# Cross attention: the second projection pass as two 64-row products shared by both batches, and keys times context as one block of 512 columns

**Trace summary.** The page is one execution under the profiler, slowest core; times in us unless marked ns, Lnnn a source line. Parts: engine busy times, 40 slices in busy tenths (PEclk is TensorE's granted clock), DMA queues, the critical chain, the costliest instruction groups (busy, mean ns, idle before and its releaser), DMA issues. The chain is left out here.

```text
span 1121.7 us, 24292 instructions
## 1 busy us (share of the span) xinstructions
PE 1069.0 (95%) x8672; PEld 793.0 (71%) x8672; DVE 681.7 (61%) x1358; ACT 554.8 (49%) x1147; POOL 427.5 (38%) x412
## 2 busy tenths in 40 slices
PE   5999999999997879999999999999799999999996
PEld 5578678668665657777777777777577777777774
DVE  3553553553555758888888888888635444443533
ACT  4423423423434656777777776776234343434332
POOL 4412412412414435555555555554222222222222
PEclk9999999999998889999999999999899999999999
DMA  7221021021020452222111122210000000000001
GB/s 231 52 56 37 19 56 37 19 56 37 19 47 13 111 188 48 57 63 47 47 47 47 47 48 62 49 47 10 1 1 1 19 19 19 0 19 19 19 1 38
DMA packets 47609, 49.12 MB, mean 44 GB/s; under 512 B 21728, under 2 KB 31712, under 8 KB 47584
## 3 DMA queue, kind: packets, MB, share of 16 engines
q1 hardware_dynamic: 47584, 48.78, 16.7%
HBM read 31.99 MB, written 4.19 MB: 32 GB/s over the span
## 5 line engine op out<-in xcount | busy, mean ns | idle before, releaser
L712 POOL TENSOR_TENSOR e<-e,q_inv 128x512 f32<-128x512 f32 x128 | 131.0, 1045 | 83.8 <-DVE q_inv L876 81.5
L1258 POOL TENSOR_TENSOR h_lo<-h,h_hi 128x256 f16<-128x256 f32 x112 | 75.1, 671 | 222.5 <-ACT h_hi L1291 221.7
L219 POOL TENSOR_TENSOR prob<-prob,neg_max 128x512 f32<-128x512 f32 x64 | 66.5, 1043 | 225.9 <-DVE neg_max L378 225.9
L1379 DVE TENSOR_TENSOR h<-ps_c,gate 128x256 f32<-128x256 f32 x112 | 47.1, 421 | 160.8 <-ACT gate L1287 160.5
L1287 ACT ACTIVATE gate<-ps_c 128x256 f32<-128x256 f32 x112 | 43.0, 384 | 190.8 <-PE ps_c L1452 190.7
L1066 PEld LDWEIGHTS ps_b<-ident,e 128*128 128x128 f32 x1024 | 120.9, 142 | 21.7 <-POOL e L712 1.9
L1066 PE MATMUL ps_b<-ident,e 128*128 128x128 f32 x1024 | 134.6, 275 | 1.4 <-POOL e L712 1.3
L1452 PE MATMUL ps_c<-x2T_hi,wg 128*128 128x256 f16 x448 | 104.9, 274 | 3.3 <-DVEq L1321 3.3
L1452 PE MATMUL ps_c<-x2T_lo,wg 128*128 128x256 f16 x448 | 104.8, 274 | 0.0
L1452 PE MATMUL ps_c<-x2T_hi,wu 128*128 128x256 f16 x448 | 104.7, 274 | 0.0
L1452 PE MATMUL ps_c<-x2T_lo,wu 128*128 128x256 f16 x448 | 104.6, 274 | 0.0
(11 more groups left out here) (171 smaller groups left out, 2451.4 us busy)
## 6 DMA issues: line engine op xcount, KB each, us to landing
c_raw<-in_ctx SPq DMA_DIRECT2D x32, 256.0 KB, 3.9
x_raw<-y SPq DMA_DIRECT2D x64, 128.0 KB, 2.3
xT<-in_xT SPq DMA_DIRECT2D x8, 512.0 KB, 3.5
xb<-in_x SPq DMA_DIRECT2D x8, 512.0 KB, 3.5
k_diag<-kT SPq DMA_DIRECT2D x64, 64.0 KB, 2.4
ctxT<-in_ctxT SPq DMA_DIRECT2D x32, 128.0 KB, 2.4
out<-result SPq DMA_DIRECT2D x8, 512.0 KB, 2.8
wg<-in_wgT SPq DMA_DIRECT2D x1, 1792.0 KB, 8.0
```

Of the source, the lines that this page charges most:

```text
L219: pool.tensor_tensor(scores, scores, neg_max[:, s % 4, :].unsqueeze(2).broadcast_to([P, HC, L]), ALU.add).then_inc(shift_done, 1)
L712: pool.tensor_tensor(es, es, q_inv[:, n, b, :].unsqueeze(2).broadcast_to([P, XH, HW]), ALU.mult)\
L1258: pool.tensor_tensor(h_lo[:, f, :], h[:, f % 2, :], h_hi[:, f, :], ALU.subtract).then_inc(h_ready, 1)
```

**Timings so far.**

- time, median of 3 runs: 1122.78 us (1119.95 to 1125.38)
- the profiled execution, its span: 1121.7 us
- cross attention, about: 360 to 785 us of the span
- PE busy: 1069.0 us (95%)
- DVE busy: 681.7 us (61%)
- ACT busy: 554.8 us (49%)
- POOL busy: 427.5 us (38%)

**Computes.**

```python
# 32 batches; q = x is (32, 64, 512), k = v = ctx is (32, 64, 512)
# DIM = 64, HEADS = 8, DIM_HEAD = 64, HIDDEN = 512; Wq, Wk, Wv: (512, 64), Wo: (64, 512)
def _L0_xattn_ref(q, k, v, Wq, Wk, Wv, Wo, bo, g):
    b = q.shape[0]
    qh = jnp.einsum('bcn,oc->bon', q, Wq).reshape(b, HEADS, DIM_HEAD, -1)
    kh = jnp.einsum('bcn,oc->bon', k, Wk).reshape(b, HEADS, DIM_HEAD, -1)
    vh = jnp.einsum('bcn,oc->bon', v, Wv).reshape(b, HEADS, DIM_HEAD, -1)
    qh = jax.nn.softmax(qh, axis=-2) * SCALE
    kh = jax.nn.softmax(kh, axis=-1)
    context = jnp.einsum('bhdn,bhen->bhde', kh, vh)
    out = jnp.einsum('bhde,bhdn->bhen', context, qh)
    out = out.reshape(b, HIDDEN, -1)
    out = jnp.einsum('bcn,oc->bon', out, Wo) + bo[None, :, None]
    norm = jnp.maximum(jnp.sqrt(jnp.sum(out * out, axis=1, keepdims=True)), 1e-12)
    return out / norm * g * np.sqrt(DIM)

x = _layernorm(x + _L0_attn_ref(x, ...), axis=-1)
x = _layernorm(x + _L0_xattn_ref(x, ctx_4096, ctx_4096, ...), axis=-1)
x = _layernorm(x + _L0_ffn_ref(x, ...), axis=-1)
```

**Patch.** The weights are now kept as two tiles, `w_high` with the rounded part in both halves of the rows and `w_low` with the low part in both. The data tiles hold their high and low parts over each other as before, but for the second batch of a pair the order is reversed: high part in rows 64 to 127. The first pass of a projection, of 128 rows, gives high times high plus high times low. The second multiplies the 64 low rows of the weights with the 64 high rows of the data, rows 0 to 63 for the first batch and 64 to 127 for the second, one right after the other, into their two PSUM banks. The product of the two low parts is no longer computed. Both first passes now stand ahead of both second passes. The copies of the transposed keys go into one tile of 512 columns, and `keys_ctx` runs once a pair, behind the first query transposes, with 8 matmuls of 512 columns in place of 32 of 128. GpSimd's split takes two instructions of 64x512 where one of 64x1024 stood.

```diff
--- before.py
+++ after.py
@@ -39,8 +39,8 @@
 
 
         self.w_raw = [sb(f"xw_raw{i}", [P, D]) for i in range(2)]
-        self.w_same = [sb(f"xw_same{i}", [P, D], F32R) for i in range(2)]
-        self.w_cross = [sb(f"xw_cross{i}", [P, D], F32R) for i in range(2)]
+        self.w_high = [sb(f"xw_high{i}", [P, D], F32R) for i in range(2)]
+        self.w_low = [sb(f"xw_low{i}", [P, D], F32R) for i in range(2)]
         self.bo = sb("xbo", [P, 1])
         self.c_raw, self.c_split = sb("c_raw", [P, 2, D]), sb("c_split", [P, 2, D], F32R)
         self.wvo = sb("wvo", [P, XH, HW])
@@ -50,10 +50,12 @@
         self.c_in, self.c_rounded, self.c_ready = (sem(n) for n in ("c_in", "c_rounded", "c_ready"))
 
 
-def low_part(pool, split, raw, half):
-
-    rows = slice(L * half, L * half + L)
-    return pool.tensor_tensor(split[rows], raw[rows], split[rows].bitcast(F32), ALU.subtract)
+def low_parts(pool, split, raw):
+
+    for b in range(2):
+        rows = slice(L * (1 - b), L * (1 - b) + L)
+        ins = pool.tensor_tensor(split[rows, b, :], raw[rows, b, :], split[rows, b, :].bitcast(F32), ALU.subtract)
+    return ins
 
 
 def attention_phase(nc, ident, x_d, xT_d, wT_d, b_d, bo_d, bv_d, y1, stats, cross, xwT_d, xwv_d, xwoT_d, xbo_d,
@@ -233,13 +235,12 @@
 
                 pool.wait_ge(xb_ready, NT)
                 for w in range(2):
-                    pool.wait_ge(cross.w_rounded, 2 * w + 2)
-                    low_part(pool, cross.w_same[w], cross.w_raw[w], 1).then_inc(cross.w_split, 1)
-                    pool.wait_ge(cross.w_split, 2 * w + 1)
-                    low_part(pool, cross.w_cross[w], cross.w_raw[w], 0).then_inc(cross.w_split, 1)
-                    pool.wait_ge(cross.w_split, 2 * w + 2)
+                    pool.wait_ge(cross.w_rounded, w + 1)
+                    pool.tensor_tensor(cross.w_low[w][:, :], cross.w_raw[w][:, :],
+                                       cross.w_high[w][:, :].bitcast(F32), ALU.subtract).then_inc(cross.w_split, 1)
+                    pool.wait_ge(cross.w_split, w + 1)
                 pool.wait_ge(cross.c_rounded, 1)
-                low_part(pool, cross.c_split, cross.c_raw, 1).then_inc(cross.c_ready, 1)
+                low_parts(pool, cross.c_split, cross.c_raw).then_inc(cross.c_ready, 1)
 
             @block.scalar
             def _(act):
@@ -297,8 +298,8 @@
 
                     if n < 2:
                         act.wait_ge(cross.w_in, 64)
-                        for w in (cross.w_same, cross.w_cross):
-                            act.activation(w[n][:, :], cross.w_raw[n][:, :], ACT.Copy).then_inc(cross.w_rounded, 1)
+                        act.activation(cross.w_high[n][:, :], cross.w_raw[n][:, :], ACT.Copy)\
+                           .then_inc(cross.w_rounded, 1)
                     else:
                         act.wait_ge(cross.c_in, 32)
                         act.activation(cross.c_split[:, :, :], cross.c_raw[:, :, :], ACT.Copy)\
@@ -583,7 +584,7 @@
 
 
 
-    w_same, w_cross, wvo, bo = cross.w_same, cross.w_cross, cross.wvo, cross.bo
+    w_high, w_low, wvo, bo = cross.w_high, cross.w_low, cross.wvo, cross.bo
     c_raw, c_split, c_in, c_rounded, c_ready = cross.c_raw, cross.c_split, cross.c_in, cross.c_rounded, cross.c_ready
     with ExitStack() as c:
         def sb(name, shape, dt=F32):
@@ -596,7 +597,7 @@
         x_split = sb("x_split", [P, 2, D], F32R)
         ctxT = sb("ctxT", [P, DC, 2, HW])
         e = sb("e", [P, 4, 2, D])
-        kT = sb("ekT", [P, 2, 2, DC, P])
+        kT = sb("ekT", [P, 2, DC, D])
         q = sb("qs", [P, 2, DC, D])
         gT = sb("gT", [P, D])
         m = sb("m", [P, 2, DC, HW])
@@ -679,7 +680,7 @@
                     sp.wait_ge(x_ready, i + 1)
                     sp.sem_inc(sp_waited, 1)
                     load_x(i + 1)
-                    sp.wait_ge(g_done, 4 * i + 4)
+                    sp.wait_ge(g_done, i + 1)
                     sp.sem_inc(sp_waited, 1)
                     load_ctxT(i + 1)
 
@@ -704,7 +705,7 @@
 
                 def split_ctx(i):
                     pool.wait_ge(c_rounded, i + 1)
-                    low_part(pool, c_split, c_raw, 1).then_inc(c_ready, 1)
+                    low_parts(pool, c_split, c_raw).then_inc(c_ready, 1)
 
                 def divide(i, n, b):
                     pool.wait_ge(inv_done, 8 * i + 2 * n + b + 1)
@@ -718,7 +719,7 @@
                             divide(i - 1, 3, b)
                         pool.wait_ge(q_ready, 8 * i)
                     pool.wait_ge(x_rounded, i + 1)
-                    low_part(pool, x_split, x_raw, 1).then_inc(x_ready, 1)
+                    low_parts(pool, x_split, x_raw).then_inc(x_ready, 1)
                     pool.wait_ge(x_ready, i + 1)
                     if not first:
                         squares(i - 1)
@@ -773,7 +774,7 @@
                 def copy_k(i, j):
                     for b in range(2):
                         act.wait_ge(t_done, 16 * i + 2 * j + b + 1)
-                        act.activation(kT[:, j % 2, b, :, :], t_bank(b).rearrange("p (n k) -> p n k", k=P), ACT.Copy)\
+                        act.activation(kT[:, b, :, P * j:P * j + P], t_bank(b).rearrange("p (n k) -> p n k", k=P), ACT.Copy)\
                            .then_inc(tcopy_done[b], 1)
 
                 def copy_q(i, n, batches=(0, 1)):
@@ -783,7 +784,7 @@
                                        ACT.Copy).then_inc(tcopy_done[b], 1)
 
                 def copy_g(i):
-                    act.wait_ge(g_done, 4 * i + 4)
+                    act.wait_ge(g_done, i + 1)
                     act.activation(gT[:, :], G, ACT.Copy).then_inc(gT_ready, 1)
 
                 def copy_y(i):
@@ -895,7 +896,7 @@
                 def copy_k(i, j):
                     for b in range(2):
                         dve.wait_ge(t_done, 16 * i + 2 * j + b + 1)
-                        dve.tensor_copy(kT[:, j % 2, b, :, :], t_bank(b).rearrange("p (n k) -> p n k", k=P))\
+                        dve.tensor_copy(kT[:, b, :, P * j:P * j + P], t_bank(b).rearrange("p (n k) -> p n k", k=P))\
                            .then_inc(tcopy_done[b], 1)
 
                 def copy_q(i, n, batches=(0, 1)):
@@ -1036,20 +1037,24 @@
                         pe.wait_ge(c_ready, i + 1)
                     for b in range(2):
                         pe.wait_ge(exp_done, 16 * i + 2 * j + b + 1)
-                        for r, w in enumerate((w_same[0], w_cross[0])):
-                            ins = pe.matmul(proj_bank(j, b), w[:, P * j:P * j + P], c_split[:, b, :],
-                                            start=(r == 0), stop=(r == 1))
-                        ins.then_inc(p_done, 1)
+                        pe.matmul(proj_bank(j, b), w_high[0][:, P * j:P * j + P], c_split[:, b, :],
+                                  start=True, stop=False)
+                    for b in range(2):
+                        high = slice(L * b, L * b + L)
+                        pe.matmul(proj_bank(j, b), w_low[0][high, P * j:P * j + P], c_split[high, b, :],
+                                  start=False, stop=True).then_inc(p_done, 1)
 
                 def project_q(i, n):
                     if n == 0:
                         pe.wait_ge(x_ready, i + 1)
                     for b in range(2):
                         pe.wait_ge(exp_done, 16 * i + 8 + 2 * n + b + 1)
-                        for r, w in enumerate((w_same[1], w_cross[1])):
-                            ins = pe.matmul(proj_bank(n, b), x_split[:, b, P * n:P * n + P], w[:, :],
-                                            start=(r == 0), stop=(r == 1))
-                        ins.then_inc(p_done, 1)
+                        pe.matmul(proj_bank(n, b), x_split[:, b, P * n:P * n + P], w_high[1][:, :],
+                                  start=True, stop=False)
+                    for b in range(2):
+                        high = slice(L * b, L * b + L)
+                        pe.matmul(proj_bank(n, b), x_split[high, b, P * n:P * n + P], w_low[1][high, :],
+                                  start=False, stop=True).then_inc(p_done, 1)
 
                 def shift_q(i, n):
                     for b in (range(2) if n in tensor_shifts else ()):
@@ -1074,14 +1079,13 @@
                     pe.wait_ge(q_ready, 8 * i + 2 * n + 2)
                     transpose_e(8 * i + 4 + n, n)
 
-                def keys_ctx(i, j):
-                    for b in range(2):
-                        pe.wait_ge(tcopy_done[b], 8 * i + j + 2)
-                    if j == 0:
-                        pe.wait_ge(ctxT_in, 32 * i + 32)
+                def keys_ctx(i):
+                    for b in range(2):
+                        pe.wait_ge(tcopy_done[b], 8 * i + 5)
+                    pe.wait_ge(ctxT_in, 32 * i + 32)
                     for n in range(DC):
                         for b in range(2):
-                            ins = pe.matmul(G[HW * b:HW * b + HW, P * j:P * j + P], ctxT[:, n, b, :], kT[:, j % 2, b, n, :],
```

(8 more changed lines are left out.)

**Effect.** The edit cost 1.1% of the run time.

The changed kernel takes 1133.36 us (median of 4 runs, 1131.62 to 1135.75) against 1121.47 us for the kernel before (4 runs). The ratio is 1.0106, 95% interval 1.0079 to 1.0132: slower by about 12 us, where 10 us less were forecast.

A forecast was written before the change was run, and what follows sets the result against it. TensorE, busy throughout, could shed 38 us, but VectorE was taken to become the limit: 0.15 plus 0.5 is 0.65 us a pair, 10 us in all, giving 1113 us, range 1095 to 1123.

The forecast's parts named there:

- each of eight projections a pair sheds one pass of four, 1.85 us: Cross attention projections on TensorE: with two 64-row passes side by side, each loses a 0.23 us pass, 1.85 us a pair.
- the main sum: Cross attention, TensorE: 1.85 us from projections plus about 0.5 from keys times context, 2.35 a pair, 38 over 16 pairs.
- case for a slower kernel: 64-row products run one after another, TensorE empties 0.1 us per shape change, 16 times a pair: about 1140 us.
- VectorE becomes the limit: Cross attention: VectorE, busy 21.58 of 25 us, has only 3.4 idle us, so TensorE's full saving isn't expected.
- The projected saving: Cross attention, per pair: 0.15 us from VectorE's long wait plus 0.5 from its other waits, 0.65 us, 10 us in all.
- keys times context in one block saves 0.5 us a pair: Cross attention, TensorE: four blocks of about 1.03 us become 8 matmuls, about 3.6 us, saving about 0.5 a pair.
- from the other waits: VectorE's idle time outside its long wait, 0.7 us in 25, can mostly go: 0.5 us a pair.
- VectorE's long wait, for the first query projection: VectorE's 2.74 us wait hangs on a chain from key maximum to projection that hardly shortens: 0.15 us a pair.

**Why the prediction was wrong.**

**Main cause.** The forecast was 10 us less, and the measured time was 12 us more. Each of the eight projections of a pair changes TensorE from tiles of 128 rows to tiles of 64 and back, and that costs more than the pass it saves. Running the two 64-row products side by side saves 0.23 us: with both in the same half of the rows a projection took 1.33 us in place of 1.10. The two changes of shape cost 0.30 us within the projection, 1.33 us against 1.04 for the same number of products of 128 rows, and about 0.05 us more in most of the transposes behind. With the second pass over 128 rows again, and all else of the change left in, the kernel took 1123.8 us against 1133.4 us with the change and 1122.3 us before. With the number of shape changes doubled it took 1199 us. The Trainium skill states a rule on the page "TensorEngine Tiling (Array Packing)", section "Key Properties": changing the tiling mode, not just the tile, drains TensorE. The traces agree in that every step into or out of 64 rows is longer; the price of about 0.15 us a change is theirs, the page has none. They also show that the weights of the product behind a change begin to load only with that product, where between two products of 128 rows in the same projection they begin 0.23 us ahead. How much of the price is the emptying and how much that late load was not measured.

**Step that failed: "each of eight projections a pair sheds one pass of four, 1.85 us".** The pass is shed and nothing is gained, as the price of the shape changes was left out of the main sum. Eight projections with two changes each cost 8 x 0.30 = 2.4 us a pair, and the transposes behind them 0.36; less the 1.85 that is about 0.9. With the projections changed and keys times context left in its four blocks, a pair took 26.95 us against 26.01. The prediction had a price, at an estimated 0.1 us a change that no row stood behind, only in its case for a slower kernel, and coupled it there to products that don't run side by side. They do run side by side, and the kernel is slower all the same. Kept in the main sum, even 0.1 us a change would have taken 1.6 us a pair from the 1.85.

**Step that failed: VectorE becomes the limit.** The projected saving was cut to 0.65 us a pair because VectorE was to have no time left. This followed from the first step. TensorE stayed busy 26.4 of the 26.7 us of a pair, and VectorE's work was 22.1 us of it, where it had been 22.4 of 26.0.

**Right in size, but not kept: keys times context in one block saves 0.5 us a pair.** The block takes 3.58 us in place of four of 1.03. But the four blocks had stood where TensorE waits for exponentials, and without them the third query projection waits: with all passes over 128 rows and the single block, its start and its length together grew by about 0.9 us, and the pair came out at 26.06 us, against 26.01 before. That kernel also has the new order of the passes, so the block was not measured quite alone; with 64-row passes it took 0.27 us off a pair, 26.68 against 26.95. Of the 0.5 us that were to come "from the other waits" of VectorE none appeared. Its wait for the first key maximum, which now follows the block, grew from 0.25 to 0.85 us; with four blocks and the 64-row passes it was 0.24.

**Right that VectorE's long wait, for the first query projection, hardly shortens.** It was judged to hang on a chain that the change leaves as it is. It grew from 2.74 to 3.22 us, since the first batch's projection is now complete only behind both first passes and a change of shape. With the new order but no change of shape it was 3.09 us.

**Not foreseen: the second pair.** Four of the 12 us arose in one pair, in which a context load stands behind the feed-forward weights. TensorE's granted clock fell to 1.2 GHz and stayed there for about 10 us of work in place of 6; by estimate, the 4 us more of work at half speed account for some 2 us. With the second pass over 128 rows and the block left in, that pair had 4 us of work at the half clock and was 36.0 us long, against 38.9 with the change and 34.9 before it. With the weight loads moved away, the distance between the two kernels fell from 11.9 to 9.2 us, near the 0.67 us of each steady pair times 14. How the 4 us split between the wait and the clock was not measured, and each length is from one profiled execution.

**What to carry to other kernels.**

Small row tiles save a pass only if the array stays in one tile shape long enough: price every change of shape, in and out, before the passes saved. Here two changes cost more than one pass of 512 columns. By estimate from these numbers, two such pairs of 64-row products in a row would save 2 x 0.23 = 0.46 us for one change in and one out, at 0.30 to 0.35; no run tried it. And small products between dependent steps may be hiding a wait: merging them to save their overhead can give the saving back as that wait, as the third query projection did here.

**What was not expected of the hardware.**

- A change between 128-row and 64-row tiles lengthened the step from product to product from 0.23 to 0.42 or 0.43 us when it came at every product, in both directions. Over a whole projection the price was 0.15 to 0.17 us a change, since the first step was 0.34 us already without one.
- The weights of a product behind such a change began to load with the product itself, and not 0.23 us ahead of it as between two products of 128 rows in one projection.
- Two 64-row products of 512 columns on different halves of the rows spanned 0.50 us, like one alone; on the same half 0.73 us, so that one alone costs 0.23 us, no less than a product of 128 rows. The Trainium skill says so on the page "TensorE: Matmul & The Clock Gate", section "Why this matters for your kernels", for 32 rows: a single small product takes the time of a full one and the gain is in running tiles together. These runs show the same for 64 rows.
- In the second pair TensorE came back to full clock after 4 to 14 us of work at half clock, and not in the order of the waits before: 4 us of work behind a wait of 8.7 us, 10 behind 8.2, and almost 14 behind 3.4 (the kernel with four changes of shape).
- Moving the feed-forward weights behind the context loads took 8.6 us off the kernel before: the load of one pair, held up once, had cost nearly nine microseconds.
